# Second mixing layer of a four-layer hybrid: the same operations in a new order on all four engines

## Chip, cores and metric

The kernel runs on one core of a Trainium2 chip. What is measured is the device time of one execution in microseconds (us), weights and input already in the chip's memory. All data is 32-bit floating point unless a row says otherwise.

## What is computed

The input has 16 sequences of 256 positions with 128 channels. Four layers follow one another, each added to its input: a gated linear attention, an attention with a mixture of eight experts (ffn), the second mixing layer (an RWKV block), and the ffn layer again. The change touches the RWKV block alone. Cut to what matters, it computes for each sequence:

```python
h  = layer_norm(layer_norm_plain(x)) * ln1_g + ln1_b     # normed twice: the block gets a normed x
hp = shift(h)                                            # the position before
k, v, r = (mix of h and hp) @ w_tk, @ w_tv, sigmoid(@ w_tr)
y  = wkv(time_decay, time_first, k, v)                   # a recurrence over the 256 positions
x  = x + r * y
h2 = layer_norm(x) * ln2_g + ln2_b
kk = square(relu(mix(h2, shift(h2)) @ w_ck))
x  = x + sigmoid(mix(h2, shift(h2)) @ w_cr) * (kk @ w_cv)
```

The ffn layer behind it attends over the 16 sequences at each position, so it can't begin before the last of the 16 sequences has left this block.

## The kernel before

The block is the function `rwkv_phase`. One sequence is a unit `u`, and there are `UNITS` = 16 of them. Each unit goes through about fifty operations on four engines: POOL (GpSimd) does small statistics and some sums, ACT (ScalarE) all exponentials, logarithms and copies out of PSUM, DVE (VectorE) the scans and the two-operand arithmetic, PE (TensorE) products and transposes. Nearly every buffer is doubled (`u % 2`).

The order is written out by hand as a software pipeline. On each engine a Python loop over rounds `n` is unrolled, and in round `n` a block that begins `if 0 <= n - s < UNITS` does its operation for unit `n - s`, where `s` is the block's stage. So every round of an engine holds one operation of each kind, each for another unit, always in the same order. An engine takes its instructions strictly in that order: one that waits for a semaphore holds up all behind it. Semaphores count units, `s_xp >= u + 1` says that unit `u`'s `xp` is there.

Names that the steps below use, with the line of each:

- POOL: the **norms** (L1459 to L1470), statistics of the incoming x for two units, the first half in an even round (`sve`, `rs1`, `t1`, `t2`) and the second in an odd one (`t3` ... `nm12`). Because `hn` has four buffers, the norms of round u wait for `xp` of unit u - 5 (L1454). The **second statistics** (L1474 to L1479: `ve`, `nmean`, `rst`, `nm`), for short sm; `yv` (L1483), `ry` (L1488), `out` (L1493, writes x), `xs` (L1498).
- ACT: `hn` (L1396), `h2` (L1403, waits for `nm`), `gs` (L1408), `h2T` (L1412, out of PSUM after two transposes), `lnQ` (L1416, waits for the scan `Q`), `rkA` and `rkB` (L1420, L1424), `hT` (L1428), `kk` (L1358), `vs` (L1373), `X` (L1385).
- DVE: `sst` or `smv` (L1536, L1540; statistics of x for two units, four instructions in every round), `wkv`, `Q` and `m` (scans), `e12` (L1556), `mu`, `muc`, `lam` (L1576, waits for `lnQ`), `dh2` and `ck` (L1569, L1571; they wait for `h2T`), `xp` (L1586, waits for `w` from PE), `gc` (L1595).
- PE: transposes `hT_ps`, `w`, `h2T_ps`; products `k`, `v`, `r`, `cr`, `kkA` and `kkB` (L1337, L1275), `kv` (L1285).

In the kernel before, one round of POOL is: norms, sm, `yv`, `ry`, `out`, `xs`. One round of DVE ends `... e12, Q, m, dh2, ck, lam, mu, xp, gc, muc`. One round of ACT is `kk, Gi, G, lw, vs, ge, sw, X, gl, hn, h2, gs, h2T, lnQ, rkA, rkB, hT`.

Of the kernel before, what the change touches and what calls it, by code (L numbers as in the profile page):

```python
# [1162 lines left out]
def rwkv_phase(nc, C, F, W, x_dram, out_dram):  # L1163
# [9 lines left out]
    FC = DF // P  # L1173
    LIM = 30.0
    PAIRS, TWO = UNITS // 2, 2 * CT
    with ExitStack() as ctx:
# [85 lines left out]
        def _(pe):  # L1262
# [6 lines left out]
            for n in range(UNITS + 6):  # L1269
                if 0 <= n - 5 < UNITS:  # L1270
                    u = n - 5
                    if u > 0:
# [27 lines left out]
                if 0 <= n - 2 < UNITS:  # L1300
                    u = n - 2
                    if u > 0:
                        pe.wait_ge(s_gc, u)
                    shifted("r", r_ps, hT[u % 2]).then_inc(s_r, 1)
# [411 lines left out]
```

## Time and profile before

| | us |
|---|---|
| median of 3 runs | 826.41 |
| lowest, highest of the 3 | 820.57, 827.61 |
| the profiled execution | 823.68 |
| its span on the core | 821.8 |
| the RWKV block in it, first instruction on x to the last one | 403.17 to 585.26 |

The profile is of one execution. Its rows name for each engine (or each DMA queue) the line, the operation, the tiles written and read, when it began and how long it took; a bracket says how long the engine had been idle before and what it waited for. PEld is the loading of weights into TensorE. DVE, ACT and POOL overlap the start of one instruction with the end of the one before by some 0.1 us, so the work of a round is read from start to start.

### The profile page before, as it was taken

What the parts mean: (1) busy time and instruction counts of PE and PEld (TensorE: products, weight loads), DVE (VectorE), ACT (ScalarE), POOL (GpSimd) and SP (SyncE); (2) the same over time, 40 slices, a digit from 0 to 9 for tenths busy, and PEclk for the clock granted to TensorE, in tenths of its full rate; (3) what the DMA queues carried; (4) which work ended last, traced back from release to release, by engine and by line L of the source; (5) the groups of instructions that cost most, each with busy time, mean ns of one, the idle gap of its engine ahead of it and who ended that gap; (6) DMA issues with size and microseconds to landing.
All of it is one profiled execution on the core that took longest, in us unless ns stands there. A gap on an engine that the chain in (4) does not pass through costs nothing.

```text
span 821.8 us, 16980 instructions
## 1 busy us (share of the span) xinstructions
PE 656.9 (80%) x5124; PEld 575.3 (70%) x5124; DVE 579.2 (70%) x2038; ACT 543.9 (66%) x1429; POOL 474.9 (58%) x700
## 2 busy tenths in 40 slices
PE   3999999749999669993057888897389998589990
PEld 2788888648888539993046767786378887389980
DVE  2999888238888745775178899896259898437871
ACT  2787876249889537661267888897379898267740
POOL 4467665334677623778356777755235786507774
PEclk9999999679899779997588999999789999599995
DMA  8900101100011156641300000011100111366610
GB/s 277 285 21 28 39 27 40 38 20 2 28 41 52 52 164 180 185 120 39 109 1 2 20 27 27 28 36 30 45 1 9 45 40 53 103 179 175 184 50 29
DMA packets 51479, 58.12 MB, mean 71 GB/s; under 512 B 5472, under 2 KB 42080, under 8 KB 51264
## 3 DMA queue, kind: packets, MB, share of 16 engines
q1 hardware_dynamic: 45104, 42.33, 18.0%
q0 software_dynamic: 5568, 13.54, 4.7%
q10 hardware_dynamic: 720, 1.18, 0.4%
q8 instruction: 43, 0.70, 0.3%
q14 instruction: 44, 0.36, 0.1%
HBM read 39.30 MB, written 19.83 MB: 72 GB/s over the span
## 4 chain that ended last, share of the span: by engine, by line
PE 24%; DVE 8%; POOL 7%; issue 5%; ACT 4%; DMA 2%; SPq 0%; POOLq 0%; DVEq 0%; ACTq 0%
PE ffn_ps L977 4%; PE ffn_ps L1003 4%; PE ffn_ps L547 3%; PE ffn_ps L598 1%; PE ffn_ps L593 1%; PE ffn_ps L574 1%; PE ffn_ps L568 1%; PE rk_ps L1285 1%; ACT rk_h L1403 1%; DVE rk_Q L1560 1%; PE rk_ps L1265 1%; POOL rk_rs L1467 1%; PE rk_ps L1266 1%; PE ffn_ps L576 1%; POOL out_dram L961 1%
## 5 line engine op out<-in xcount | busy, mean ns | idle before, releaser
L1040 ACT ACTIVATE ffn_exp_hh<-ffn_ps,ffn_exp_wst 128x128 f32<-128x128 f32 x312 | 83.1, 413 | 41.7 <-PE ffn_ps L977 39.5
L977 PE MATMUL ffn_ps<-ffn_exp_yT,ffn_exp_wst 128*128 128x128 f32 x624 | 75.0, 280 | 4.5 <-ACT ffn_exp_yT L1046 4.5
L977 PEld LDWEIGHTS ffn_ps<-ffn_exp_yT,ffn_exp_wst 128*128 128x128 f32 x624 | 73.0, 196 | 5.4 <-ACT ffn_exp_yT L1046 5.4
L674 POOL DMA_INDIRECT scratch_rows<-ffn_att_row,ffn_att_dest x64 | 65.3, 1020 | 18.0 <-issue 15.0
L1003 PE MATMUL ffn_ps<-ffn_w,ffn_exp_hh 128*128 x624 | 73.1, 275 | 0.1
L1003 PEld LDWEIGHTS ffn_ps<-ffn_w,ffn_exp_hh 128*128 128x128 f32 x624 | 71.2, 192 | 0.4 <-issue 0.4
L643 ACT ACTIVATE ffn_q_spread<-ffn_ps,ffn_weights 32x256 f32<-32x256 f32 x128 | 59.7, 466 | 4.5 <-PE ffn_ps L598 2.6
L547 PE MATMUL ffn_ps<-ffn_att_kT,ffn_q_spread 128*128 128x32 f32 x512 | 60.0, 271 | 0.0
L547 PEld LDWEIGHTS ffn_ps<-ffn_att_kT,ffn_q_spread 128*128 128x128 f32 x512 | 59.7, 192 | 0.4 <-ACT ffn_att_kT L620 0.4
L636 ACT ACTIVATE ffn_probs_spread<-ffn_ps 32x256 f32<-32x256 f32 x128 | 47.8, 374 | 5.7 <-PE ffn_ps L540 4.5
L961 POOL DMA_INDIRECT x_rows<-ffn_exp_z,ffn_exp_to x39 | 40.7, 1044 | 16.6 <-issue 8.6
L961 POOL DMA_INDIRECT out_dram<-ffn_exp_z,ffn_exp_to x39 | 40.1, 1027 | 16.6 <-issue 8.6
L681 POOL TENSOR_TENSOR ffn_att_hb<-ffn_att_h,ffn_weights 128x256 f32<-128x256 f32 x32 | 23.3, 728 | 34.8 <-DVE ffn_att_r L707 34.7
L1090 DVE TENSOR_TENSOR ffn_exp_r<-ffn_ps,ffn_exp_yb 128x512 f32<-128x512 f32 (+1 forms) x20 | 13.5, 677 | 41.9 <-PE ffn_ps L1003 41.9
L949 POOL TENSOR_SCALAR ffn_exp_ve<-ffn_exp_mv 128x4 f32<-128x4 f32 (+1 forms) x20 | 8.1, 406 | 50.3 <-DVE ffn_exp_mv L1097 49.8
L388 POOL TENSOR_TENSOR gla_gg<-gla_gc,gla_gs 128x512 f32<-128x512 f32 x16 | 20.4, 1277 | 26.7 <-ACT gla_gs L319 26.7
L1309 PE MATMUL rk_ps<-consts,rk_hn 128*128 128x128 f32 x32 | 7.5, 323 | 33.4 <-ACT rk_hn L1396 33.4
L1285 PEld LDWEIGHTS rk_ps<-rwkv_weights,rk_kk 128*128 128x128 f32 x256 | 31.0, 192 | 1.5 <-ACT rk_kk L1358 0.8
L1285 PE MATMUL rk_ps<-rwkv_weights,rk_kk 128*128 128x128 f32 x256 | 31.2, 275 | 0.6 <-DVE rk_o L1552 0.6
L244 PE MATMUL gla_ps<-gla_v,gla_am 128*128 128x64 f32 x256 | 31.5, 278 | 0.0
L582 PE MATMUL ffn_ps<-consts,ffn_att_h 128*128 128x128 f32 x64 | 14.0, 305 | 21.4 <-DVE ffn_att_h L754 21.4
L244 PEld LDWEIGHTS gla_ps<-gla_v,gla_am 128*128 128x128 f32 x256 | 30.9, 198 | 0.0
(264 smaller groups left out, 2150.0 us busy)
## 6 DMA issues: line engine op xcount, KB each, us to landing
ffn_exp_wst<-in_w1b_dram SPq DMA_DIRECT2D x34, 322.0 KB, 3.4
ffn_exp_row<-scratch_rows SPq DMA_DIRECT2D x74, 128.5 KB, 2.1
ffn_x<-x SPq DMA_DIRECT2D x32, 128.0 KB
ffn_w1b<-in_w1b_dram SPq DMA_DIRECT2D x1, 2576.0 KB, 17.6
scratch_rows<-in_pads_dram SPq DMA_DIRECT2D x2, 1028.0 KB, 21.5
gla_x<-in_x_dram SPq DMA_DIRECT2D x16, 128.0 KB, 4.3
ffn_w<-in_w_dram SPq DMA_DIRECT2D x1, 2048.0 KB, 10.0
x<-gla_x SPq DMA_DIRECT2D x16, 128.0 KB, 2.8
```

Of the source, the lines that this page charges most:

```text
L244: nc.tensor.matmul(o_ps(ch)[:, 64 * hd:64 * hd + 64], am[u % 2][:, hd, ch, :], v[u % 2][:, ch, 64 * hd:64 * hd + 64], start=(hd == 0), sto ...
L388: G_.tensor_tensor(gg[u % 2][:, :, :], gc[u % 2][:, :, :], gs[u % 2][:, :, :], ALU.mult).then_inc(s_gg, 1)
L547: last = nc.tensor.matmul(s_ps[:, 32 * pair:32 * pair + 32], qx[u % 2][:, 2 * pair:2 * pair + 2, :, :], kT[u % 2][:, 32 * pair:32 * pair + ...
L636: last = A(ptx[u % 2][rows, :, k, :], tiles(pt_ps[rows, :]), ACT.Copy)
L643: last = A(qx[u % 2][rows, :, hd, :], q_ps[rows, :].rearrange("p (l s) -> p l s", s=16), ACT.Identity, bias=bq[rows])
L674: last = G_.indirect_dma_start(F["scratch_rows"], bass.IndirectOffsetOnAxis(ap=dest[u // 2 % 2][:, at:at + 1], axis=0), row[u % 4][:, t, : ...
L681: G_.tensor_tensor(hb[u % 2][:, :, :], h[u % 2][:, :, :], bo.unsqueeze(1).to_broadcast([P, CT, P]), ALU.add).then_inc(s_hb, 1)
L961: nc.gpsimd.indirect_dma_start(out_rows, bass.IndirectOffsetOnAxis(ap=to[n][:, j:j + 1], axis=0), z[n % 3][:, j, :], None).then_inc(s_stor ...
L977: last = nc.tensor.matmul(hh_ps[j][:, P * f:P * f + P], wst[n % STAGES][j][:, P * f:P * f + P], yT[:, j, :], start=True, stop=True)
L1003: last = nc.tensor.matmul(out_ps[n % 2][:, P * j:P * j + P], hh[n % 2][:, j, f, :], w2[:, bass.ds(experts[j] * (FC * D) + f * D, D)], star ...
L1040: last = nc.scalar.activation(hh[k][:, j, f, :], hh_ps[j][:, P * f:P * f + P], ACT.Relu, bias=w[j][:, DF + f:DF + f + 1])
L1285: last = nc.tensor.matmul(kv_ps[:, P * t:P * t + P], kk[u % 2][:, f, P * t:P * t + P], wcv[:, f, :], start=(f == 0), stop=(f == FC - 1))
```

## The change

No operation is added or removed; what each computes and for how many elements stays. On each engine the blocks of a round stand in another order, and some have another stage. Two waits that the new order implies are dropped (PE's `kkA` on `s_sqA`, DVE's `gc` on `s_r`). The rounds of one engine in the new order:

- POOL: sm, `xs`, `yv`, `ry`, `out`, norms. The stages of all but the norms are one higher, that of `xs` two.
- DVE: `muc`, `st`/`mv`, `al`/`bv`, `wkv`, `sst`/`smv`, `d1`, `e12`, `d2`, `Q`, `m`, `o`, `mu`, `lam`, `dh2`/`ck`, `xp`, `gc`. The stages are one higher, that of `muc` two; `sst`/`smv` keep theirs.
- ACT: `h2T`, `rkB`, `vs`, `kk`, `Gi`, `G`, `hT`, `rkA`, `lw`, `X`, `ge`, `sw`, `gl`, `hn`, `h2`, `gs`, `lnQ`. `h2T`, `rkB`, `vs` and `hT` go from the end of a round to the beginning of the next, and with them `lnQ` stands ahead of `h2T`.
- PE: `h2T_ps`, `hT_ps`, `v`, `w`, `cr`, `kkA`, `kkB`, `r`, `k`, `kv`, with `k` and `r` one stage lower, `kkB` and `kv` too, `v` one higher.

The diff, cut to the blocks that the prediction speaks of (the blocks left out move in the same way):

```diff
         @block.tensor
-            for n in range(UNITS + 6):
+            for n in range(UNITS + 5):
...
-                if 0 <= n - 1 < UNITS:
-                    u = n - 1
-                    pe.wait_ge(s_hT, u + 1)
-                    if u > 0:
-                        pe.wait_ge(s_mu, u)
-                    shifted("k", k_ps, hT[u % 2]).then_inc(s_k, 1)
...
                     pe.wait_ge(s_ck, u + 1)
-                    if u > 0:
-                        pe.wait_ge(s_sqA, u)
...
+                if n < UNITS:
+                    u = n
+                    pe.wait_ge(s_hT, u + 1)
+                    if u > 0:
+                        pe.wait_ge(s_mu, u)
+                    shifted("k", k_ps, hT[u % 2]).then_inc(s_k, 1)
...
         @block.scalar
+                if 0 <= n - 5 < UNITS:
+                    u = n - 5
+                    act.wait_ge(s_h2Tt, u + 1)
+                    A(h2T[u % 2][:, 1:L + 1], h2T_ps, ACT.Identity, bias=ln2b, scale=ln2g).then_inc(s_h2T, 1)
...
-                if 0 <= n - 4 < UNITS:
-                    u = n - 4
-                    act.wait_ge(s_h2Tt, u + 1)
-                    A(h2T[u % 2][:, 1:L + 1], h2T_ps, ACT.Identity, bias=ln2b, scale=ln2g).then_inc(s_h2T, 1)
                 if 0 <= n - 2 < UNITS:
                     u = n - 2
                     act.wait_ge(s_Q, u + 1)
                     A(lnQ[u % 2][:, :], Q[u % 2][:, 0:L], ACT.Ln).then_inc(s_lnQ, 1)
...
         @block.gpsimd
-            for n in range(UNITS + 7):
+            for n in range(UNITS + 8):
+                if 0 <= n - 6 < UNITS:
+                    u = n - 6
+                    pool.wait_ge(s_st, u + 1)
...
+                if 0 <= n - 7 < UNITS:
+                    u = n - 7
+                    if u >= 2:
+                        pool.wait_ge(s_out, u - 1)
+                    G_.tensor_tensor(xs[u % 2][:, :, :], xp[u % 2][:, :, :], x[:, u * CT:u * CT + CT, :], ALU.add).then_inc(s_xs, 1)
...
                 if n < UNITS:
                     u = n
                     pool.wait_ge(s_sx, u // 2 * 2 + 2)
...
-                if 0 <= n - 5 < UNITS:
-                    u = n - 5
-                    pool.wait_ge(s_st, u + 1)
...
-                if 0 <= n - 5 < UNITS:
-                    u = n - 5
-                    if u >= 2:
-                        pool.wait_ge(s_out, u - 1)
-                    G_.tensor_tensor(xs[u % 2][:, :, :], xp[u % 2][:, :, :], x[:, u * CT:u * CT + CT, :], ALU.add).then_inc(s_xs, 1)
 
         @block.vector
-            for n in range(JOINT + 9):
+            for n in range(JOINT + 10):
...
-                if 0 <= n - 7 < UNITS:
-                    u = n - 7
+                if 0 <= n - 6 < UNITS:
+                    u = n - 6
+                    dve.wait_ge(s_muc, u + 1)
+                    dve.wait_ge(s_lnQ, u + 1)
+                    V.tensor_tensor(lam[u % 2][:, :], muc[u % 2][:, :], lnQ[u % 2][:, :], ALU.add).then_inc(s_lam, 1)
+                if 0 <= n - 8 < UNITS:
+                    u = n - 8
                     dve.wait_ge(s_h2T, u + 1)
...
                     V.scalar_tensor_tensor(ck[u % 2][:, :], dh2[u % 2][:, :], cmixk, before, ALU.mult, ALU.add).then_inc(s_ck, 1)
-                if 0 <= n - 5 < UNITS:
-                    u = n - 5
-                    dve.wait_ge(s_muc, u + 1)
-                    dve.wait_ge(s_lnQ, u + 1)
-                    V.tensor_tensor(lam[u % 2][:, :], muc[u % 2][:, :], lnQ[u % 2][:, :], ALU.add).then_inc(s_lam, 1)
-                if 0 <= n - 4 < UNITS:
-                    u = n - 4
-                    dve.wait_ge(s_m, u + 1)
-                    V.tensor_tensor(mu[u % 2][:, :], m[u % 2][:, 0:L], k_ps, ALU.subtract).then_inc(s_mu, 1)
...
-                    if u < UNITS:
-                        dve.wait_ge(s_r, u + 1)
```

## Rows read from the trace of the kernel before

**Rows 1.** Windows: length, busy us (instructions) by engine, PEclk, DMA share, GB/s.

```profile
398.00:590.00 192.00, 139.97 (x800) 119.94 (x800) 145.34 (x402) 146.31 (x336) 116.36 (x222) 0.89 0.11 33
480.00:490.00 10.00, 7.97 (x50) 6.94 (x50) 9.79 (x28) 8.77 (x20) 7.39 (x14) 1.00 0.09 26
490.00:500.00 10.00, 7.96 (x50) 6.94 (x50) 8.42 (x23) 8.63 (x20) 7.26 (x14) 1.00 0.09 28
```

**Rows 2.** Timeline, POOL: start, us, engine, line, operation, tiles [idle before <-releaser].

```profile
476.07 0.23 POOL L1459 TENSOR_SCALAR rk_sve<-rk_smv 128x4 f32<-128x4 f32 x1 [1.29 <-DVE rk_xp L1586]
...
479.94 0.33 POOL L1479 TENSOR_TENSOR rk_nm<-rk_nmean,rk_rst 128x2 f32<-128x2 f32 x1
480.29 0.72 POOL L1483 TENSOR_TENSOR rk_yv<-rk_d,rk_vs 128x256 f32<-128x256 f32 x1
481.84 0.74 POOL L1488 TENSOR_TENSOR rk_ry<-rk_yv,rk_gs 128x256 f32<-128x256 f32 x1 [0.83 <-ACT rk_gs L1408]
482.54 0.97 POOL L1493 TENSOR_TENSOR rk_x<-rk_o,rk_xs 128x256 f32<-128x256 f32 x1
483.59 0.79 POOL L1498 TENSOR_TENSOR rk_xs<-rk_xp,rk_x 128x256 f32<-128x256 f32 x1
485.65 0.23 POOL L1465 TENSOR_SCALAR rk_t<-rk_t 128x4 f32<-128x4 f32 x1 [1.28 <-issue]
...
490.13 0.55 POOL L1479 TENSOR_TENSOR rk_nm<-rk_nmean,rk_rst 128x2 f32<-128x2 f32 x1
```

**Rows 3.** Timeline, ACT, the same stretch.

```profile
480.30 0.88 ACT L1403 ACTIVATE rk_h<-rk_xp,rk_nm,rk_rst 128x128 f32<-128x128 f32 x2 [0.88 <-POOL rk_nm L1479]
481.09 0.61 ACT L1408 ACTIVATE rk_gs<-rk_gl 128x512 f32<-128x512 f32 x1
481.71 0.57 ACT L1412 ACTIVATE rk_h2T<-rk_ps,rwkv_weights 128x256 f32<-128x256 f32 x1
482.18 0.41 ACT L1416 ACTIVATE rk_lnQ<-rk_Q 128x256 f32<-128x256 f32 x1
...
490.72 0.88 ACT L1403 ACTIVATE rk_h<-rk_xp,rk_nm,rk_rst 128x128 f32<-128x128 f32 x2 [1.57 <-POOL rk_nm L1479]
```

**Rows 4.** Timeline, DVE, the same stretch.

```profile
472.78 0.54 DVE L1569 TENSOR_TENSOR rk_dh<-rk_h2T 128x256 f32<-128x256 f32 x1 [1.45 <-ACT rk_h2T L1412]
473.36 0.84 DVE L1571 SCALAR_TENSOR_TENSOR rk_ck<-rk_dh,rwkv_weights,rk_h2T 128x256 f32<-128x256 f32 x1
474.12 0.94 DVE L1576 TENSOR_TENSOR rk_lam<-rk_muc,rk_lnQ 128x256 f32<-128x256 f32 x1
...
475.32 0.59 DVE L1586 SCALAR_TENSOR_TENSOR rk_xp<-rk_hn,rk_sd,rk_ps 128x128 f32<-128x128 f32 x2
...
480.47 0.83 DVE L1556 TENSOR_SCALAR rk_e<-rk_X 128x512 f32<-128x512 f32 x1
...
482.52 0.40 DVE L1569 TENSOR_TENSOR rk_dh<-rk_h2T 128x256 f32<-128x256 f32 x1
...
489.55 0.41 DVE L1556 TENSOR_SCALAR rk_e<-rk_X 128x512 f32<-128x512 f32 x1
...
492.72 0.54 DVE L1569 TENSOR_TENSOR rk_dh<-rk_h2T 128x256 f32<-128x256 f32 x1 [1.45 <-ACT rk_h2T L1412]
```

**Rows 5.** Waits, 450 to 550 us: engine, line <- releaser: us in total, times, longest.

```profile
PE rk_ps L1298 <- ACT rk_h L1403: 16.2, 9, 2.5
...
ACT rk_h L1403 <- POOL rk_nm L1479: 11.0, 10, 1.6
```

**Rows 6.** Timeline, DVE: first xp; dh2 of units 0, 10 and 15.

```profile
425.11 0.60 DVE L1586 SCALAR_TENSOR_TENSOR rk_xp<-rk_hn,rk_sd,rk_ps 128x128 f32<-128x128 f32 x2
...
433.54 0.76 DVE L1569 TENSOR_TENSOR rk_dh<-rk_h2T 128x256 f32<-128x256 f32 x1 [2.68 <-ACT rk_h2T L1412]
...
532.95 0.97 DVE L1569 TENSOR_TENSOR rk_dh<-rk_h2T 128x256 f32<-128x256 f32 x1 [1.70 <-ACT rk_h2T L1412]
...
575.97 0.69 DVE L1569 TENSOR_TENSOR rk_dh<-rk_h2T 128x256 f32<-128x256 f32 x1 [0.39 <-ACT rk_h2T L1412]
```

More of the change, by code:

```diff
@@ L1299, in _ @@
                     last.then_inc(s_h2Tt, 1)
[L1300 to L1304, printed above, removed]
                 if n < UNITS:
@@ L1339, in _ @@
                     last.then_inc(s_kkA, 1)
+                if 0 <= n - 4 < UNITS:
+                    u = n - 4
+                    if u > 0:
+                        pe.wait_ge(s_sqB, u)
+                    for f in range(2, 4):
+                        last = nc.tensor.matmul(kk_ps[:, 1, 256 * (f % 2):256 * (f % 2) + 256], wck[:, P * f:P * f + P], ck[u % 2][:, :],
+                                                start=True, stop=True)
+                    last.then_inc(s_kkB, 1)
+                if 0 <= n - 1 < UNITS:
+                    u = n - 1
+                    if u > 0:
+                        pe.wait_ge(s_gc, u)
+                    shifted("r", r_ps, hT[u % 2]).then_inc(s_r, 1)
+                if n < UNITS:
+                    u = n
+                    pe.wait_ge(s_hT, u + 1)
+                    if u > 0:
+                        pe.wait_ge(s_mu, u)
+                    shifted("k", k_ps, hT[u % 2]).then_inc(s_k, 1)
+                if 0 <= n - 5 < UNITS:
+                    u = n - 5
+                    pe.wait_ge(s_qB, u + 1)
+                    if u > 0:
+                        pe.wait_ge(s_o, u)
+                    for t in range(CT):
+                        for f in range(FC):
+                            last = nc.tensor.matmul(kv_ps[:, P * t:P * t + P], kk[u % 2][:, f, P * t:P * t + P], wcv[:, f, :],
+                                                    start=(f == 0), stop=(f == FC - 1))
+                    last.then_inc(s_kv, 1)
         @block.scalar
@@ L1541, in _ @@
                     last.then_inc(s_sx, 1)
+                if 0 <= n - 7 < UNITS:
+                    u = n - 7
+                    dve.wait_ge(s_bv, u + 1)
+                    V.tensor_tensor(d1[u % 2][:, :], wkv[u % 2][:, 0:L], vs[u % 2][:, :], ALU.subtract).then_inc(s_d1, 1)
                 if 0 <= n - 6 < UNITS:
                     u = n - 6
+                    dve.wait_ge(s_X, u + 1)
+                    V.tensor_scalar(e12[u % 2][:, :, :], X[u % 2][:, :, :], 1.0, None, ALU.min).then_inc(s_e12, 1)
+                if 0 <= n - 7 < UNITS:
+                    u = n - 7
                     dve.wait_ge(s_d1, u + 1)
```

160 lines of the change are left out of this document (70 added, 90 removed).

## Prediction

> **What bounds the kernel now.** The windows come first [rows 1]. The RWKV block takes some 190 of the 822 us, and no engine is full in it: ACT and DVE are busy 146 and 145 us, PE 140. The next layer needs all 16 sequences, so what the block gives or loses shows in full in the end. The reader should therefore look for a ring of waits that returns once per round, and the timelines have it.
>
> Follow one unit from `dh2` on DVE [rows 4]. `dh2`, `ck`, `lam`, `mu`, `xp` run without a gap from 472.78 to 475.91 (475.32 + 0.59), 3.13 us. POOL stands idle in front of the norms until then and starts them 0.16 later, at 476.07; norms and sm run without a gap to the end of `nm`, 479.94 + 0.33 = 480.27, so 4.20 us [rows 2]. ACT has waited 0.88 us for `nm` and starts `h2` at 480.30; `gs` follows, then `h2T` at 481.71 to 482.28 [rows 3]. With the 0.03 that DVE takes after `h2T`, the ring is 3.13 + 0.16 + 4.20 + 0.03 + 1.98 + 0.03 = 9.53 us. The odd half is longer: POOL's chain runs from 485.65 to 490.68, 5.03 us, and DVE reaches the end of the `xp` before it only 0.15 ahead of that, at 485.50, since its `dh2` at 482.52 came late, behind 9.74 us of its own work. The two rounds together, 472.78 to 492.72, are 12.72 + 0.15 + 5.03 + 0.04 + 2.00 = 19.94 us: 9.97 a round, every piece of it accounted for. The waits say the same: ACT's `h2` on POOL, then PE on that `h2` [rows 5].
>
> What each engine has to do in a round lies below that. ACT: about 8.7 (8.77 and 8.63 busy in two windows of 10 us). PE: 7.97 at a granted clock of 1.00, its 2.4 GHz level [rows 1]. DVE: 9.74 in a round with `sst`, and 492.72 - 482.52 - 1.45 = 8.75 in one with `smv`, 9.25 on average, some of it waiting for a port, as follows.
>
> **DVE and POOL keep each other out.** `e12` takes 0.83 us at 480.47 while POOL's `yv` runs from 480.29 to 481.01; it ends 0.29 after `yv`. `out`, begun 0.02 after `dh2` at 482.52, takes 0.97 and ends 0.59 after it; `lam` takes 0.94 beside an `xs` [rows 2, 4]. So an arithmetic instruction of one engine on SBUF waits for the other's to end and then needs its bare 0.3 or 0.6 us. One meeting costs up to 0.6.
>
> **The change, step by step.** No duration changes by itself; what changes is which instructions stand in the ring.
>
> DVE: `mu` and `lam` go ahead of `dh2`. They fill 475.32 - 474.12 = 1.20 us between `ck` and `xp` [rows 4], and that leaves the ring: -1.20. ACT: `lnQ` goes ahead of `h2T`, 0.41 less the 0.1 by which starts overlap: +0.31 [rows 3]. POOL: sm still follows the norms directly, and the norms still wait for `xp`, so its 4.20 or 5.03 stay. The ring becomes 9.53 - 0.89 = 8.64 in one round and, counted in the same way from `dh2` (482.52 to 485.50, 2.98), 2.98 + 0.15 + 5.03 + 0.04 + 2.00 - 0.89 = 9.31 in the other: 8.98 on average.
>
> Now what becomes late next. `lam`, directly ahead of `dh2`, waits for `lnQ`. With `nm` ending at 0, `lnQ` runs from 1.43 to 1.84, `h2T` to 2.31, and `dh2` could begin at 2.34. `lam` begins at 1.87, and POOL, which does `xs` and `yv` first and then waits for `gs` (0.03 + 0.79 + 0.61 + 0.15), has begun `ry` at 1.57 and holds the port to 2.30. `lam` then ends near 2.58 and `dh2` starts 0.15 late. Where `xs`, now right behind `nm`, first meets `d2` or `Q`, `Q` ends about 0.55 later; then `m`, `o`, `mu`, `lam` come later and `dh2` starts near 2.87, 0.53 late. Behind it, `dh2` meets `out` as `ck` does today, so that is the old price in another place. I take the mean of the two, 0.3: a round of **9.3 us**. The bounds: 8.7, ACT's own work, if the meetings fall apart; 9.75 for the case of rival B.
>
> The Trainium skill, "SBUF — State Buffer", section "SBUF: two separate sides", speaks against this order: VectorE and GpSimd share a port pair that is an exclusive lock, taken by a VectorE instruction with two SBUF inputs or in its two-port mode, and the loser blocks for the whole instruction. The rows above agree (0.83 against 0.41 of the free `e12` at 489.55). By a rule that shared bandwidth the 0.3 would vanish and the round be 8.98, some 3 us less in all.
>
> The other edits cost nothing by themselves. `xs` ahead of `yv`: 0.79 and two of 0.7 bring `ry` to 2.3, and PE's `w` is done near 2.9, before DVE wants it for `xp` at 3.9; without that cover, the delay of `ry` would add one for one. `k` in the round of its `hT`: the product lies beside `rkA` to `hn`, and `m` wants it over 2 us later. `rkA` now stands ahead of `lw`, `X` and `hn`, and waits for `kkA`; `h2`, two transposes, `h2T`, `dh2`/`ck`, `kkA`, `rkA` and so to the next `h2` add up to some 8.8, under 9.3. No DMA is issued from the engines that move; SP's stores wait for `out` alone and lie beside the rounds. Two dropped waits: PE and DVE reach these points later than the awaited work, nothing gained.
>
> **The sum.** `dh2` of units 0 and 10 lie 532.95 - 433.54 = 99.41 apart, 9.94 a round [rows 6]; ten rounds at 9.3 are 93.0: **-6.4**. The five rounds from unit 10 to 15 (43.02 us) have no norms. Their ring loses the same 0.89, but DVE and ACT are nearly full there (8.6 a round), so I credit half: **-2.2**, between 0 and -4.5. The filling: the first `xp` (425.11) and the first `dh2` (433.54) hang on the first unit's own chain; with `k` one round earlier, `m` and `mu` of unit 1 run ahead of `lam`, and unit 0's second half finds its engines freer. I estimate **-1**, between -2.5 and +1, from the 8.4 us between these two rows, of which the norms and sm alone are 5. The drain behind the last `dh2` keeps its chain: 0. Together -9.6. From the profiled execution, 823.68, that is 814.1. The median shown (826.41) lies 2.7 above that execution and the mean of all four times (824.6) 0.9 above; I add the 0.9: **815.0**.
>
> **Rivals.** *A, nothing is late.* The meetings on the port fall apart and ACT's 8.7 bounds: ten rounds give -12.4, the tail -4.5, the filling -1: 807. For it: DVE's 9.25 less two or three meetings of 0.5 is about 8. Against it: POOL has four long instructions in each round and DVE hardly a gap.
>
> *B, the change moves the wait.* DVE's `sst`/`smv` waits for the norms of three rounds back (L1530). Today these ended a round earlier; with the stages raised by one they are those that end directly ahead of sm. So norms, `sst`, `d1`, `e12`, `d2`, `Q`, `m`, `o`, `mu`, `lam`, `dh2`, `ck`, `xp` become a ring on DVE: 0.15 + 2.6 (norms) + 0.1, and the DVE pieces without meetings, which I estimate at 5.5 (the 9.74 round less three meetings of 0.5, less nine instructions from `gc` to `wkv` at 0.3): 8.3; with three meetings at 0.5 in each round, 9.8. Ten rounds at 9.75 give -1.9, the tail nothing, the filling -1: 821.7, no difference that shows. For it: `nm12` ends, by my timetable, only 0.1 before `sst` is due. Against it: three meetings in every round are the worst case.
>
> *C, slower: PE falls to its lower clock.* In the new order PE stands inside ACT's round (`rkA` waits for `kkA` of the same round). PE has 9.3 - 7.97 = 1.3 us to spare in a round; at 1.2 GHz each microsecond costs half a microsecond of work, so up to 2.6 us of low clock in a round stay hidden. Beyond, half a microsecond is lost for each. To lose the gain of 10 and another 8 it takes 36 us of low clock beyond the 39 hidden in 15 rounds, a granted clock of about 0.73 between 433 and 576. Then 835 or more, 838 at 0.70. Against it: the whole block has 0.89 [rows 1], and PE's longest idle times, up to 2.5 us in front of the `h2` transposes [rows 5], get shorter with the round.
>
> **Chances.** Forecast 0.56 (its own range 810 to 820), A 0.14, B 0.24, C 0.06. About 1%, 8.3 us, is what a measurement of this kernel can tell from no change; the border is 818.1 from the median. Of the forecast's 0.56 some 0.46 lie below it: faster 0.60, same 0.34, slower 0.06. A and B lie at 807 and 821.7; a microsecond beyond each, for the spread between them and the runs, leaves out about a tenth on either side: 806 to 823.
>
> **What would show it.** Right: the starts of `dh2` 9.3 apart between units 1 and 10 (9.94 before); `lam` still at 0.7 to 0.95 beside `ry`; POOL idle only in front of the norms. A shows as ACT without idle time at 8.7. B shows as DVE idle in front of `sst`/`smv`, released by `t2` or `nm12`. C shows as PEclk under 0.75 in the block's windows and ACT waiting in front of `rkA`. The forecast is wrong if the norms no longer run directly into sm, or if `h2` waits for something other than `nm`.

## The result, and the profile after

| | before | after |
|---|---|---|
| median of 20 executions each, us | 826.17 | 819.24 |
| lowest, highest | 820.57, 830.98 | 812.34, 824.89 |
| ratio of after to before, 95% interval | | 0.9922, 0.9901 to 0.9942 |
| profiled execution: span | 821.8 | 820.3 |
| RWKV block in it, first `sst` to the end of the last `out` | 182.1 | 173.1 |
| filling: to `dh2` of unit 0 | 30.4 | 29.2 |
| ten rounds: `dh2` of unit 0 to unit 10, a round | 9.94 | 9.45 |
| five rounds: `dh2` of unit 10 to unit 15 | 43.0 | 40.1 |
| drain: to the end of the last `out` | 9.3 | 9.3 |
| second ffn layer, its first `sst` to the end | 228.9 | 235.7 |

The kernel is faster by 6.9 us, 0.8%. The interval of the ratio leaves out 1, so there is a gain, but it is less than the 1% that the prediction took as its border. Its 815.0 was 4.2 too low, its range 806 to 823 held. The block lost 9.0 us in the profiled executions, but their spans differ by only 1.5: the second ffn layer, which the change does not touch, was 6.8 us longer in the one of after. (Ratios leave disturbed executions out and medians don't, so that the two can differ by some tenths of a per cent.)

The windows of the kernel after answer to [rows 1]: length, busy us (instructions) by engine, granted clock, DMA share, GB/s.

```profile
398.00:590.00 192.00, 139.30 (x806) 117.88 (x807) 146.05 (x429) 146.44 (x339) 120.75 (x231) 0.92 0.12 34
480.00:490.00 10.00, 8.51 (x53) 7.36 (x53) 9.06 (x26) 8.92 (x22) 7.83 (x15) 1.00 0.09 26
490.00:500.00 10.00, 9.05 (x57) 7.67 (x56) 9.26 (x27) 9.46 (x23) 7.91 (x14) 1.00 0.10 28
```

Over the two windows of 10 us together each engine is busy longer (DVE by 0.1 us alone), and the granted clock stays at 1.00, the 2.4 GHz level. The ring in the same stretch, DVE of the kernel after, answers to [rows 4]:

```profile
471.02 0.74 DVE L1575 TENSOR_TENSOR rk_lam<-rk_muc,rk_lnQ 128x256 f32<-128x256 f32 x1 [0.61 <-ACT rk_lnQ L1426]
471.68 0.95 DVE L1580 TENSOR_TENSOR rk_dh<-rk_h2T 128x256 f32<-128x256 f32 x1
472.67 0.48 DVE L1582 SCALAR_TENSOR_TENSOR rk_ck<-rk_dh,rwkv_weights,rk_h2T 128x256 f32<-128x256 f32 x1
473.07 0.60 DVE L1588 SCALAR_TENSOR_TENSOR rk_xp<-rk_hn,rk_sd,rk_ps 128x128 f32<-128x128 f32 x2
...
480.20 0.74 DVE L1575 TENSOR_TENSOR rk_lam<-rk_muc,rk_lnQ 128x256 f32<-128x256 f32 x1 [0.61 <-ACT rk_lnQ L1426]
480.86 0.95 DVE L1580 TENSOR_TENSOR rk_dh<-rk_h2T 128x256 f32<-128x256 f32 x1
```

POOL of the kernel after in that stretch, which answers to [rows 2]:

```profile
473.83 0.23 POOL L1485 TENSOR_SCALAR rk_sve<-rk_smv 128x4 f32<-128x4 f32 x1 [1.48 <-DVE rk_xp L1588]
...
476.34 0.23 POOL L1452 TENSOR_SCALAR rk_ve<-rk_mv 128x2 f32<-128x2 f32 x1
476.64 0.82 POOL L1453 TENSOR_SCALAR rk_nmean<-rk_mv 128x2 f32<-128x2 f32 x1
477.14 0.86 POOL L1455 TENSOR_TENSOR rk_rst<-rk_ve,consts 128x2 f32<-128x2 f32 x1
478.08 0.27 POOL L1457 TENSOR_TENSOR rk_nm<-rk_nmean,rk_rst 128x2 f32<-128x2 f32 x1
478.32 0.72 POOL L1462 TENSOR_TENSOR rk_xs<-rk_xp,rk_x 128x256 f32<-128x256 f32 x1
...
479.94 0.72 POOL L1471 TENSOR_TENSOR rk_ry<-rk_yv,rk_gs 128x256 f32<-128x256 f32 x1 [0.21 <-ACT rk_gs L1422]
480.62 0.91 POOL L1476 TENSOR_TENSOR rk_x<-rk_o,rk_xs 128x256 f32<-128x256 f32 x1
483.00 0.23 POOL L1491 TENSOR_SCALAR rk_t<-rk_t 128x4 f32<-128x4 f32 x1 [1.47 <-issue]
```

ACT of the kernel after, which answers to [rows 3]:

```profile
478.39 0.88 ACT L1417 ACTIVATE rk_h<-rk_xp,rk_nm,rk_rst 128x128 f32<-128x128 f32 x2 [0.30 <-POOL rk_nm L1457]
479.18 0.62 ACT L1422 ACTIVATE rk_gs<-rk_gl 128x512 f32<-128x512 f32 x1
479.70 0.40 ACT L1426 ACTIVATE rk_lnQ<-rk_Q 128x256 f32<-128x256 f32 x1
480.00 0.55 ACT L1355 ACTIVATE rk_h2T<-rk_ps,rwkv_weights 128x256 f32<-128x256 f32 x1
```

Read it round. From the start of `dh2` at 471.68 to the end of `xp` at 473.67 are 1.99 us; 0.16 later POOL begins the norms, and norms and sm end with `nm` at 478.35, after 4.52; `h2` begins 0.04 later, `lam` 1.81 after `h2`, `dh2` 0.66 after `lam`: 9.18. The odd half is 9.72, since its norms and sm take 5.07. POOL still stands idle until `xp` is there (1.48), and still goes from the norms straight into sm: the ring that the prediction described is still the ring, half a microsecond shorter. One piece of it is another: `h2T` is done at 480.55, and `dh2` begins at 480.86 only because `lam`, ahead of it, has waited for `lnQ`.

Waits between 450 and 550 us in the kernel after (us in total, times, longest), against [rows 5]:

```profile
PE rk_ps L1274 <- ACT rk_h L1417: 8.2, 10, 1.2
DVE rk_lam L1575 <- ACT rk_lnQ L1426: 6.9, 10, 1.3
POOL rk_sve L1485 <- DVE rk_xp L1588: 5.9, 4, 1.5
...
ACT rk_h L1417 <- POOL rk_nm L1457: 5.2, 9, 0.9
```

PE's wait for `h2` fell from 16.2 to 8.2, ACT's for `nm` from 11.0 to 5.2, and DVE, which stood 1.45 us in every second round in front of `dh2` [rows 4], now stands 0.7 us in each round in front of `lam`, until `lnQ` is there.

### The profile page after: what moved, and what is told of

It reads as the page before. It is cut to its first block and busy times, and to the rows that moved or that the text cites. A ratio compares the mean times of both kernels' runs of the same rounds, so it can differ in the third digit from the quotient of the medians.

```text
span 820.3 us, 16951 instructions
## 1 busy us (share of the span) xinstructions
PE 660.3 (80%) x5124; PEld 576.8 (70%) x5124; DVE 575.9 (70%) x2038; ACT 541.5 (66%) x1429; POOL 479.7 (58%) x700
## 5 line engine op out<-in xcount | busy, mean ns | idle before, releaser
L977 PE MATMUL ffn_ps<-ffn_exp_yT,ffn_exp_wst 128*128 128x128 f32 x624 | 76.7, 284 | 4.2 <-ACT ffn_exp_yT L1046 4.2
L547 PEld LDWEIGHTS ffn_ps<-ffn_att_kT,ffn_q_spread 128*128 128x128 f32 x512 | 62.0, 198 | 0.4
L961 POOL DMA_INDIRECT out_dram<-ffn_exp_z,ffn_exp_to x39 | 41.7, 1070 | 15.1 <-issue 8.6
L949 POOL TENSOR_SCALAR ffn_exp_ve<-ffn_exp_mv 128x4 f32<-128x4 f32 (+1 forms) x20 | 11.6, 578 | 52.5 <-DVE ffn_exp_mv L1097 51.8
L1083 DVE SCALAR_TENSOR_TENSOR ffn_exp_z<-ffn_exp_rg,ffn_exp_rst,ffn_exp_xb 128x128 f32<-128x128 f32 x78 | 22.2, 346 | 22.0 <-issue 20.5
```

Of the source, the lines that this page charges most:

```text
L547: last = nc.tensor.matmul(s_ps[:, 32 * pair:32 * pair + 32], qx[u % 2][:, 2 * pair:2 * pair + 2, :, :], kT[u % 2][:, 32 * pair:32 * pair + ...
L961: nc.gpsimd.indirect_dma_start(out_rows, bass.IndirectOffsetOnAxis(ap=to[n][:, j:j + 1], axis=0), z[n % 3][:, j, :], None).then_inc(s_stor ...
L977: last = nc.tensor.matmul(hh_ps[j][:, P * f:P * f + P], wst[n % STAGES][j][:, P * f:P * f + P], yT[:, j, :], start=True, stop=True)
L1083: V.scalar_tensor_tensor(z[n % 3][:, j, :], rg[k][:, j, :], rst[k][:, j:j + 1], xb[n % 3][:, j, :], ALU.mult, ALU.add).then_inc(s_z, 1)
```

## The experiments

Twelve runs followed: eight new kernels, two of them twice, and before and after once more. The whole time is a blunt measure here, because executions of one kernel spread over some 10 us; so each kernel is judged by the block in its profile, and the median stands beside it. "Before" has its own median in each of the three groups of runs: 826.33, 825.28 and 824.23 us.

| kernel | block | a round (ten) | five rounds | second ffn layer | median | ratio to before, 95% interval |
|---|---|---|---|---|---|---|
| before, second profile | 181.4 | 9.97 | 42.1 | 232.5 | 825.57 (one) | |
| after, second profile | 175.0 | 9.58 | 40.1 | 232.4 | 818.71 | 0.9873, 0.9834 to 0.9912 |
| ring_only | 181.3 | 9.96 | 42.1 | 229.3 | 820.56 | 0.9929, 0.9894 to 0.9964 |
| ring_only, again | 180.3 | 9.94 | 41.0 | 230.5 | 821.31 | 0.9990, 0.9960 to 1.0019 |
| ring_pool | 177.1 | 9.72 | 40.0 | 235.2 | 820.10 | 0.9928, 0.9896 to 0.9961 |
| ring_old | 177.5 | 9.69 | 41.7 | 232.5 | 820.10 | 0.9943, 0.9917 to 0.9969 |
| xs_late | 180.3 | 9.91 | 42.1 | 229.3 | 824.04 | 0.9984, 0.9944 to 1.0023 |
| hn6 | 169.9 | 9.13 | 41.1 | 230.2 | 814.47 | 0.9869, 0.9810 to 0.9928 |
| out_wait | 169.9 | 9.36 | 38.2 | 235.3 | 813.77 | 0.9837, 0.9783 to 0.9890 |
| hn6_out | 166.3 | 8.87 | 40.1 | 233.3 | 808.94 | 0.9799, 0.9759 to 0.9838 |
| hn6_out, again | 166.2 | 8.87 | 39.9 | 229.6 | 808.08 | 0.9811, 0.9778 to 0.9844 |
| hn6_out_warm | 166.3 | 8.91 | 40.1 | 228.6 | 815.58 | 0.9910, 0.9877 to 0.9942 |

Two things in the column of ten rounds do not come from the steady round. The first round, in part at the lower level of TensorE's clock in every profile, takes 9.5 to 10.1 us in before, after and the kernels with six buffers, and 10.8 to 11.3 in the others; why is not shown. And a round in which the clock falls can be longer: the second round of after takes 9.17 us in its first profile and 10.49 in its second, where the granted clock between 439 and 452 us is 0.87. That one round makes the difference between 9.45 and 9.58. From `dh2` of unit 2 to that of unit 8, a round takes 10.01 and 10.05 in before, 9.45 twice in after, 9.89 twice in ring_only (9.78 without the one round of 11.0 that each of its profiles has, with a granted clock of 0.84 around it), 9.58 in ring_pool, 9.60 in ring_old, 9.81 in xs_late, 9.03 in hn6, 9.18 in out_wait and 8.76 in hn6_out. The granted clock is 1.00 all through these six rounds, but for before (0.96 and 0.94) and ring_only (0.97 twice).

**Is the longer ffn layer the change's doing?** Both kernels were profiled a second time, unchanged.

> The kernel before, once more, for its profile. In the two profiles so far the RWKV block became 9.0 us shorter (403.17 to 585.26 before, 404.51 to 577.56 after), but the ffn layer behind it 6.8 us longer (228.9 us and 235.7 us from its first statistics to the end of the span), with a granted clock of 0.91 in its first 40 us before and 0.80 after. Theory 1, the clock at the start of the ffn layer varies from execution to execution whatever stands ahead of it: this profile shows another length of that layer than 228.9, anywhere from 229 to 236, and a block of 182.1 within 0.5. Theory 2, the new order itself makes the next layer start at the lower clock: 228.9 within 1 again.

> The changed kernel, once more. The block takes 173.0 us within 0.5 from its first statistics to its last sum. Theory 1 (clock of the next layer at random): the ffn layer behind it takes anything from 229 to 236 and the medians differ by 7 to 9 us. Theory 2 (the new order brings the low clock): 235 or more again, and the medians differ by less than 5.

It is not: this time the second ffn layer takes 232.5 us behind the one kernel and 232.4 behind the other. The block did not repeat as closely as was expected: 181.4, a little short of 182.1 less 0.5, and 175.0 where 173.0 within 0.5 was asked for. So differences in the block of under 2 us say little. Over all fourteen profiles the length of the ffn layer follows the granted clock in it. Windows from the layer's first instruction to the end, first of before, then of after:

```profile
592.91:821.79 228.88, 186.71 (x1641) 166.34 (x1641) 155.73 (x659) 146.10 (x418) 132.38 (x171) 0.90 0.26 78
```

```profile
584.63:820.28 235.65, 194.07 (x1641) 172.91 (x1641) 156.27 (x659) 145.81 (x418) 134.61 (x171) 0.85 0.26 76
```

The same 1641 products take PE 7.4 us more at a clock of 0.85 than at 0.90, and nearly all of that comes out in the end. The other profiles fall in line: 0.91 and 228.6 (hn6_out_warm), 0.89 and 229.3 (xs_late), 0.87 and 232.5 (before, the second), 0.85 and 235.2 (ring_pool). So the block's mean gain, 181.8 less 174.0 over the two profiles of each, is 7.8 us, and the 6.9 between the medians agrees with it.

**The ring's edit alone.** Before, with `mu` and `lam` moved ahead of `dh2`, and `lnQ` ahead of `h2T`; nothing else moved.

```diff
 DVE:  ... e12, Q, m,
+  mu, lam,
   dh2, ck,
-  lam, mu,
   xp, gc, muc
 ACT:  ... h2, gs,
+  lnQ,
   h2T,
-  lnQ,
   rkA, rkB, hT
```

> The kernel before with two moves alone: on VectorE mu and lam go ahead of dh2, on ScalarE lnQ goes ahead of h2T; GpSimd and TensorE keep their old order and no stage is changed. Theory R, the gain comes from the ring xp, norms, second statistics, h2, lnQ or h2T, dh2, ck, xp, which loses lam and mu: dh2 of units 0 and 10 come 9.4 to 9.6 us apart per round (9.94 before, 9.45 with the whole change), and the block is 4 to 8 us shorter than before. Rival W, the whole layout is needed (POOL's xs in the idle time, kkA and k in the round of their inputs): 9.8 or more per round, block within 2 us of before.

> The same kernel as ring_only, once more: its one profiled execution had 9.96 us a round and a block only 0.7 us shorter than before, while its median lay 5.8 us under that of before, and such a gap can't be explained by the block. If the profiled execution was typical, a second profile shows 9.9 to 10.0 a round and a block of 180.5 to 182, and the median is within 3 us of before. If it was not typical, the block is 175 to 178, 9.4 to 9.7 a round, and the median again 5 to 6 us under before.

By itself the ring's edit brings next to nothing for the block: 9.96 and 9.94 a round against 9.94 and 9.97, a block 1.0 shorter on average. In the rounds behind the start it brings 0.1 to 0.2 (9.89, or 9.78 without the round of 11.0, against 9.97, the pair of rounds that the prediction read), far from the 0.89 of the sum. The first median lay 5.8 under before, which the block could not explain; the second run showed the same block again and a median 2.9 under, a ratio of 0.9990. The timeline of ring_only, at a granted clock of 1.00, tells why; first DVE and POOL in the one half:

```profile
494.73 0.74 DVE L1573 TENSOR_TENSOR rk_lam<-rk_muc,rk_lnQ 128x256 f32<-128x256 f32 x1 [0.79 <-ACT rk_lnQ L1412]
495.40 0.95 DVE L1578 TENSOR_TENSOR rk_dh<-rk_h2T 128x256 f32<-128x256 f32 x1
496.14 0.79 POOL L1498 TENSOR_TENSOR rk_xs<-rk_xp,rk_x 128x256 f32<-128x256 f32 x1
496.38 0.83 DVE L1580 SCALAR_TENSOR_TENSOR rk_ck<-rk_dh,rwkv_weights,rk_h2T 128x256 f32<-128x256 f32 x1
497.14 0.59 DVE L1586 SCALAR_TENSOR_TENSOR rk_xp<-rk_hn,rk_sd,rk_ps 128x128 f32<-128x128 f32 x2
```

and ACT and DVE in the other half:

```profile
502.12 0.88 ACT L1403 ACTIVATE rk_h<-rk_xp,rk_nm,rk_rst 128x128 f32<-128x128 f32 x2 [0.67 <-POOL rk_nm L1479]
503.88 0.42 ACT L1412 ACTIVATE rk_lnQ<-rk_Q 128x256 f32<-128x256 f32 x1 [0.36 <-DVE rk_Q L1560]
505.28 0.95 DVE L1578 TENSOR_TENSOR rk_dh<-rk_h2T 128x256 f32<-128x256 f32 x1
```

`lam` has left its place beside `xs`, and now `ck` stands there: 0.83 us, where it takes 0.48 in the other half. The port's wait did not leave the ring with `lam`; it belongs to `xs`, and whoever is next to it pays. From `dh2` to the end of `xp` are 2.33 us, not the 1.93 that the prediction's rows give without `lam` and `mu`; in the other half they are 1.99. So this stretch is 1.8 us shorter over the two halves than the 3.13 and 2.98 of before. But 1.4 of them are given back ahead of `dh2`: it begins 2.47 and 3.16 us after `h2`, where it began 2.01 and 2.22 after it in before. In the other half `Q` ends only at 503.85, behind DVE's other work; `lnQ`, now ahead of `h2T`, holds ACT up by 0.36, and `dh2` waits its turn behind `lam`.

**The place of `xs`, and what else is needed.** Three kernels part the change. In xs_late all is as changed, but `xs` stands behind `out` again; in ring_pool all is as before, but with the ring's edit and POOL's new order (whose only real move in the cycle is that of `xs`); in ring_old all is as changed, but the ring's edit is undone.

```diff
 xs_late, POOL:    sm,
-  xs(u-1),
   yv, ry, out,
+  xs(u),
   norms
```

> The changed kernel with POOL's `xs` put back behind `out`, for the unit that went through sm in the same round, as in the kernel before; all else as changed. There POOL stands idle 1.47 us in front of the norms, so the 0.72 us of `xs` fit in that gap. Theory K (the port keeps one engine out while the other works): `xs` then begins near the end of `out` (481.53 in the changed kernel's trace) and meets `ck` (0.48 us at 481.85, free today), which goes up to some 0.83 as in the kernel before; `ck` stands in the ring ahead of `xp`, so each of the ten rounds gets 0.3 to 0.4 us longer, 9.8 to 9.9, and the block 3 to 4.5 us longer, 176.5 to 179. Rival (no lock between them, or `ck` is not in the ring): ten rounds stay at 9.45 to 9.6 and the block at 173 to 175, or fall by up to 0.1 a round, since `yv` follows `nm` directly.

> The kernel before with `mu` and `lam` ahead of `dh2` on DVE and `lnQ` ahead of `h2T` on ACT (the kernel that kept 9.96 a round), and POOL's whole order as in the changed kernel; DVE, ACT and PE otherwise as before. In the trace without POOL's new order the odd round holds `ck` at 0.83 beside `xs` and `dh2` at 0.94 beside `out`, and in the even one `Q`, at 1.12 beside `out`, comes so late that `lnQ` waits 1.45 us. Theory P (the move of `xs` is what set the other two edits free): without `xs` the odd round loses 0.35, `Q` in the even one comes up to 0.4 earlier: 9.5 to 9.7 a round, the block 175 to 178. Rival W (the order and stages of DVE and ACT are needed too): 9.85 or more a round and a block within 2 us of 181.5.

```diff
 ring_old:
 DVE:  ... Q, m, o,
-  mu, lam,
   dh2, ck,
+  lam, mu,
   xp, gc
 ACT:
-  (end of the round before) lnQ,
   h2T,
+  lnQ,
   rkB, vs, kk ...
```

> The changed kernel with only the ring's own edit undone: `lam` and `mu` back behind `ck`, and `lnQ` back behind `h2T`; `xs`, the stages and all else stay as changed. The prediction's sum for this edit (1.20 off, 0.31 on) asks for 0.9 us a round more than the changed kernel: 10.2 to 10.4, the block 181 or more. Rival L (the place of `xs` gives the gain and the ring's edit little, since `lam` still stands ahead of `xp` whichever side of `dh2` it is on, and `mu` alone leaves): by the rows of the changed kernel `h2T` would end 0.3 earlier, `dh2` begin beside `ry` some 0.6 earlier, `ck` meet `out`, and `xp` end 0.1 to 0.3 later than now: 9.5 to 9.8 a round, the block 174 to 178.

Microseconds a round:

| | `xs` behind `out`, as before | `xs` behind sm, as changed |
|---|---|---|
| ring as before | 9.94, 9.97 (before) | 9.69 (ring_old, rest as changed) |
| ring's edit, rest as before | 9.96, 9.94 (ring_only) | 9.72 (ring_pool) |
| ring's edit, rest as changed | 9.91 (xs_late) | 9.45, 9.58 (after) |

Taking `xs` alone back costs 0.4 us a round and 6.3 us of block: of the 7.8 us of the whole change 1.5 are left. (From unit 2 to unit 8 the cost is 0.35, and 0.2 of the change's 0.6 a round are left. The block is longer than the 176.5 to 179 that was expected, because the first round takes 1.2 us and the five rounds without norms 2.0 us more than in after.) In xs_late `ck` takes 0.83 us in every round from the third on (0.485 in after), as the theory of the port had it, beside an `xs` at 484.69; of DVE in xs_late:

```profile
483.27 0.74 DVE L1575 TENSOR_TENSOR rk_lam<-rk_muc,rk_lnQ 128x256 f32<-128x256 f32 x1 [0.61 <-ACT rk_lnQ L1426]
483.94 0.95 DVE L1580 TENSOR_TENSOR rk_dh<-rk_h2T 128x256 f32<-128x256 f32 x1
484.92 0.83 DVE L1582 SCALAR_TENSOR_TENSOR rk_ck<-rk_dh,rwkv_weights,rk_h2T 128x256 f32<-128x256 f32 x1
485.68 0.60 DVE L1588 SCALAR_TENSOR_TENSOR rk_xp<-rk_hn,rk_sd,rk_ps 128x128 f32<-128x128 f32 x2
```

Behind sm, `xs` (478.32 to 479.04 in after) runs beside `m` and `o`, which read an operand from PSUM and take no longer than elsewhere:

```profile
478.29 0.67 DVE L1560 TENSOR_TENSOR_SCAN rk_m<-rk_ps,rwkv_weights 128x256 f32<-128x256 f32 x1
478.87 0.40 DVE L1566 TENSOR_TENSOR rk_o<-rk_ps,rk_gs 128x256 f32<-128x256 f32 x1
```

ring_pool, at 9.72, came out just above the 9.5 to 9.7 of its theory P: `ck` is at 0.485, but with DVE's old order `Q` still takes 1.10 in every second round. And ring_old fell to 9.69, where the prediction's sum asked for 10.2 or more: undoing the edit that was to bring 0.89 a round costs 0.17 (0.15 from unit 2 to unit 8). DVE in ring_old:

```profile
480.53 0.54 DVE L1571 TENSOR_TENSOR rk_dh<-rk_h2T 128x256 f32<-128x256 f32 x1 [1.14 <-ACT rk_h2T L1355]
481.11 0.84 DVE L1573 SCALAR_TENSOR_TENSOR rk_ck<-rk_dh,rwkv_weights,rk_h2T 128x256 f32<-128x256 f32 x1
481.87 0.41 DVE L1578 TENSOR_TENSOR rk_lam<-rk_muc,rk_lnQ 128x256 f32<-128x256 f32 x1
482.20 0.41 DVE L1582 TENSOR_TENSOR rk_mu<-rk_m,rk_ps 128x256 f32<-128x256 f32 x1
482.53 0.59 DVE L1588 SCALAR_TENSOR_TENSOR rk_xp<-rk_hn,rk_sd,rk_ps 128x128 f32<-128x128 f32 x2
```

With `xs` gone `lam` costs 0.41 there, not the 0.94 of [rows 4]. `dh2` to the end of `xp` is 2.59, and `dh2` begins 2.01 after `h2`; in the kernel after, `lam` begins 1.81 after `h2` and `xp` ends 2.65 after that. 4.60 against 4.46: that is all that the ring's edit is worth once `xs` is out of the way. The move of `xs` alone, in the kernel before, was not run; ring_old has it together with all the other moves, which PE, ACT and DVE make.

**Is it this ring?** The norms wait for `xp` only because `hn` has four buffers. With six they wait for the `xp` of one unit earlier.

```diff
-        hn, = each("hn", [P, CT, D], 4)
+        hn, = each("hn", [P, CT, D], 6)
...
-                    if u >= 5:
-                        pool.wait_ge(s_xp, u - 4)
+                    if u >= 6:
+                        pool.wait_ge(s_xp, u - 5)
```

> The changed kernel with six buffers for hn instead of four, and the norms of round u waiting for xp of unit u-6 instead of u-5, so that POOL no longer stands idle for 1.5 us in front of them. Theory R: this takes xp-norms out of the ring; what is left of it (xp, gc, muc, st, mv, second statistics, h2, lnQ, lam, dh2, ck, xp) is 1.5 + 0.1 + 2.2 + 1.7 + 0.1 + 2.65 = 8.3, so that ScalarE's own 8.65 bounds: 8.7 to 9.0 us per round instead of 9.45, the block 4 to 7 us shorter than with the change. Rival D, VectorE and GpSimd are bound by each other's port whatever the norms wait for: 9.3 or more per round and the block within 2 us of the changed kernel.

The ring was what bound: the round falls to 9.13 and POOL's waits for `xp` are gone from the list. It does not fall to ACT's own work, so expectation and rival each had half of it. The waits in hn6 show the next ring:

```profile
ACT rk_rk L1383 <- PE rk_ps L1306: 3.9, 11, 0.7
DVE rk_lam L1575 <- ACT rk_lnQ L1426: 3.8, 8, 1.0
```

ACT waits in front of `rkA` for `kkA`, which waits for `ck`, `dh2`, `lam` and so for ACT's own `lnQ`; and `dh2` still takes 0.95 beside `out` in most rounds.

**`out` away from `dh2`.** Once with a wait in the kernel after, once by place with six buffers.

```diff
 out_wait:
                     pool.wait_ge(s_xs, u + 1)
+                    if u + 2 < UNITS:
+                        pool.wait_ge(s_ck, u + 3)
 hn6_out, POOL:    sm, xs, yv, ry,
-  out,
   norms,
+  out
```

> The changed kernel with one wait more: POOL's `out` for unit u waits for the `ck` of unit u + 2, which DVE does at that moment, so `out` no longer runs beside `dh2`. POOL is idle after `out` anyway (1.47 us until `xp`). Theory K: `dh2` falls from 0.90 us on average to 0.41, `ck` and `xp` come 0.5 earlier, and since `dh2` stands in the ring xp, norms, sm, h2, h2T, dh2 the round gets 0.5 shorter: 8.9 to 9.0 us, the block 167 to 169, the whole about 5 us less than the changed kernel. `out` ends before `xp` does or some 0.1 after it. Rival 1 (the norms now wait for `out` instead): `out` begins only with the end of `ck` and ends later than `xp`: the round gets 0.1 to 0.3 shorter. Rival 2 (`dh2` is slow for another reason than `out`): `dh2` stays at 0.9 and the round at 9.45 to 9.6.

> The kernel with six buffers for `hn`, and `out` on POOL moved behind the norms, ahead of sm, without a wait added. In the trace with six buffers POOL is idle up to 0.28 us and more in front of sm, the ring from `xp` over the norms is gone, and ACT waits 0.39 us a round in front of `rkA` for `kkA`, which hangs on `lnQ`, `lam`, `dh2` (0.90 beside `out`), `ck`. Theory K: `dh2` falls to 0.41, `kkA` comes 0.5 earlier, ACT no longer waits and sets the round by its own 8.66 us: 8.7 to 8.8 in place of 9.13, the block 164 to 167 in place of 169.9, the whole 809 to 812. Rival: sm now begins later behind `out`, and `h2` waits for `nm`: 9.0 to 9.3 a round, no gain over six buffers alone.

> The kernel with six buffers for `hn` and `out` behind the norms, once more, beside the next one: 8.8 to 8.95 a round, the block 165.5 to 167.5, the whole 807 to 811. The length of the second ffn layer is expected anywhere between 229 and 236, as in the ten profiles so far.

In out_wait `dh2` falls to 0.41 on average over ten rounds, as the theory of the port says, and yet the round is only 9.36, since POOL now does `out` where it used to wait, a little longer than that:

```profile
477.83 0.41 DVE L1582 TENSOR_TENSOR rk_dh<-rk_h2T 128x256 f32<-128x256 f32 x1
478.27 0.48 DVE L1584 SCALAR_TENSOR_TENSOR rk_ck<-rk_dh,rwkv_weights,rk_h2T 128x256 f32<-128x256 f32 x1
478.68 0.60 DVE L1590 SCALAR_TENSOR_TENSOR rk_xp<-rk_hn,rk_sd,rk_ps 128x128 f32<-128x128 f32 x2
```

```profile
478.93 0.73 POOL L1478 TENSOR_TENSOR rk_x<-rk_o,rk_xs 128x256 f32<-128x256 f32 x1 [1.31 <-DVE rk_ck L1584]
479.74 0.37 POOL L1493 TENSOR_SCALAR rk_t<-rk_t 128x4 f32<-128x4 f32 x1
```

`xp` ends at 479.28, the norms begin at 479.74: rival 1. The five rounds without norms gained most, 38.2 against 40.1. In hn6_out, where the norms are not waited for so tightly, the same move brings the round to 8.87, twice, just above the 8.7 to 8.8 expected and 0.2 above ACT's own 8.7 (8.76 from unit 2 to unit 8), and the whole to 808.9 and 808.1: 16 us under before and 10 under the changed kernel.

**Does TensorE's idle time cost the ffn layer its start?** In the first ten profiles the granted clock is 0.50, its 1.2 GHz level, when the second ffn layer begins, after 11 us without a product; in some it is back at 1.00 some 7 us behind the layer's first instruction, in others 16 us.

```diff
                     last.then_inc(s_kv, 1)
+            for _ in range(32):
+                nc.tensor.matmul(hT_ps, C["ident"], hT[1][:, 1:L + 1], start=True, stop=True)
...
+            if tag == "ffn2_":
+                for _ in range(16):
+                    nc.tensor.matmul(ps[:, 0, 0:P], C["ident"], C["ident"], start=True, stop=True)
```

> As the kernel before it, with idle products on TensorE in the 11 us in which it has nothing to do between the block's last product and the ffn layer's first transpose: 32 of 128x256 behind the last product of the block, 16 of 128x128 at the beginning of the second ffn layer, results never read. All ten profiles so far show a granted clock of 0.50 when the second ffn layer begins, and back at 1.00 6.6 to 7.4 us behind its first instruction in six of them, 16.1 to 16.3 us behind it in four. Theory H (TensorE's idle time brings the low clock, and the layer's start is bound by TensorE): the clock is 1.00 or returns within 3 us, and the whole is 2 to 6 us shorter, 803 to 807. Rival 1 (the low clock comes back a little later instead, as the layer's second half shows stretches at 0.50 to 0.65 in each profile): no difference over 1 us. Rival 2 (the products themselves hold up the layer's first transposes): up to 3 us longer.

The test was mis-sized, and rival 2 took it: the products were too many. One of 128x256 shows as two records in the trace and takes 0.43 us from start to start, so that the 32 took 14 us, until 576.15. The last `out` came no later for it, but the layer began 14.4 us behind it in place of 7.4, and the median rose by 7.5 us, to 815.58. (The profiled execution, 808.5, is the fastest of its six; its block began 5.2 us earlier than that of hn6_out, again.) What the timeline of hn6_out_warm shows of PE:

```profile
562.17 13.98 PE L1342 MATMUL rk_ps<-rk_hT,consts 128*128 128x256 f32 x64
577.30 3.81 PE L1146 MATMUL ffn_ps<-consts 128*128 128x128 f32 x32 [1.16 <-PEq L29]
```

The windows around the layer's start at 578.00 show the clock at 1.00, and a fall later on:

```profile
578.00:580.00 2.00, 2.00 (x20) 2.00 (x20) 1.43 (x10) 0.55 (x1) 1.07 (x3) 1.00 0.04 12
...
588.00:590.00 2.00, 1.83 (x8) 1.26 (x7) 1.45 (x5) 0.76 (x3) 0.00 (x0) 0.50 0.00 0
```

So the idle stretch does bring the low clock at the start, as far as one profile with products in it shows. But the layer took 228.6 us against 233.3 and 229.6 in the two profiles of the same kernel without the products, both with the clock back early; what the low start costs can't be read from a spread like that. Nor does the start decide the layer's length: in out_wait the clock is back after 6 us and the layer takes 235.3, in the second profile of before after 16 and it takes 232.5. What the lengths follow is the time at the lower level over the whole layer (twice its length times what its mean granted clock lacks of 1): 42 us in hn6_out_warm, 48 in before, 62 in the second profile of before, 68 in after and in out_wait, 71 in ring_pool. What a shorter filling would bring was not tried, and why the clock comes back late in one execution and early in another stays open.

## Why the prediction came out as it did

**What bounds the kernel: right.** The ring from `xp` over norms, sm, `h2`, `h2T` and `dh2` is there in the profile after, with `lnQ` and `lam` in the place of `h2T`, and hn6, which cuts it open, shortens the round from 9.5 to 9.1.

**The sum: right to two microseconds, by a wrong share and with luck.** Ten rounds were to give 6.4 and gave 4.9 (3.8 between the second profiles, where one round at a lower clock took 1.3 back), the five rounds 2.2 and gave 2.9 (2.0), the filling 1 and gave 1.2 (0.9), the drain nothing and gave nothing. The step that failed is the central one, "that leaves the ring: -1.20". It counted the 0.94 us of `lam` as `lam`'s, but half of it was the wait for `xs` [rows 2, 4], and such a wait stays where the other engine's instruction stands; and `lam` itself never left, since it still stands ahead of `xp`, now tied to `lnQ`. Alone, the edit gives 0.0 over ten rounds and 0.1 to 0.2 behind the start (ring_only), on top of the rest 0.17 (ring_old against after); the sum had 0.89, or 0.59 with the meetings. The edit that the prediction costed at nothing, `xs` behind sm, is the one without which little of the gain is left: 0.04 of 0.44 a round over ten rounds, 0.2 of 0.6 behind the start (xs_late). That the two errors nearly cancel is luck. The second was there to be read in [rows 2, 4]: `lam` at 0.94, with an `xs` of 0.79 at that place of the round.

**The price of meetings: nearly right.** The 0.3 a round that the prediction put in for `lam` and `ry` and for `xs` and `Q` is the reason that the sum is close. `dh2` begins 2.51 after `nm` (480.86 less 478.35), where it reckoned 2.49 for the first meeting and 2.87 for the second. The second hardly happens: `Q` takes 0.68 or 0.69 for fifteen of the sixteen units. What was not reckoned is smaller: POOL's "4.20 or 5.03 stay" failed for the one half, which is 4.52, since `nmean`, two columns wide, takes 0.82 beside `d1` and `e12`, where it took 0.28 beside `sst` in the kernel before:

```profile
478.91 0.28 POOL L1475 TENSOR_SCALAR rk_nmean<-rk_mv 128x2 f32<-128x2 f32 x1
```

9.18 and 9.72 were measured for the two halves where 8.94 and 9.61 follow from its terms: +0.32 and +0.04 from POOL, +0.06 and +0.21 from `dh2` and `ck` beside `out`, less some 0.14 that `dh2` begins earlier.

**The conversion to a median.** The sum was made against 824.6, the mean of four executions; the median of twenty is 826.17, 1.6 higher. With 1.8 less gain in the block (7.8 against 9.6) that makes 3.4 of the 4.2 us.

**Rivals.** A needed the meetings to fall apart; only hn6_out comes near (8.87). B's sign, DVE idle in front of `sst` or `smv`, isn't in the profile after; it shows in out_wait, where the norms end later (0.45 in front of one `sst`, for `nm12`), so that ring was near, as the prediction said. C is out: the granted clock is 0.92 over the stretch of [rows 1], where it was 0.89. But its price for a short fall was too low. In the second round of after's second profile a granted clock of 0.87 over 13 us takes 1.7 us of PE's time; by C's terms 1.3 of them stay hidden and 0.4 are lost, and the round is 1.3 longer.

## What to carry to other kernels

Where two engines keep each other out, a wait belongs to the pair of places and not to the instruction that shows it: before crediting the removal of a slow instruction, ask what will stand beside the other engine's instruction instead. Test a new order by parts, in both directions: here the part that the sum was built on gave next to nothing alone and 0.17 a round on top of the rest. And look at single rounds, not only at their mean: the first round and one fall of the clock moved the mean of ten by as much as an edit. And when the ring is known, cutting it can be worth as much as laying it out anew: two more buffers gave 0.4 us a round on top of the change.

## What the runs showed of the hardware

- The exclusion between DVE and POOL holds for small instructions too. `nmean` on 128x2 takes 0.22 beside DVE's `sst`, at 485.98 in after, and 0.82 beside DVE's `d1` and `e12`, at 476.64; `ve` takes 0.23 there and 0.51 or 0.52 in most rounds of hn6. The Trainium skill, "SBUF — State Buffer", section "SBUF: two separate sides", says that the one that comes second blocks for the whole of the other's instruction; the runs agree: `dh2` at 480.86 ends at 481.81, 0.28 after the end of `out` at 481.53, and it takes 0.41 in all when `out` is kept away.
- An ordinary layer's length varies with the granted clock from one execution to the next: 228.9 us at 0.90, 235.7 at 0.85, with the same instructions. The Trainium skill, "TensorE: Matmul & The Clock Gate", section "What's actually happening", tells of a kernel's start that the number of slow products differs from run to run of the same kernel. Here the time at the lower level differs far behind the start too: 48 to 71 us of this layer in thirteen profiles of the same instructions. A gain of 7 us in a kernel of 826 can't be read from two single executions: here it was 1.5 in one pair and 7.2 in the other (823.6 less 816.4).
